# GpSimd's sine product waits for two of four scans

### What does this kernel compute?

```python
def _L0_attn_ref(x, Wk, Wv, Wo, freqs):
    v = (x @ Wv.T).astype(jnp.complex64)
    t = jnp.arange(T, dtype=jnp.float32)
    rotors = jnp.exp(1j * (t[:, None] * freqs[None, :])).astype(jnp.complex64)
    memory_trace = jnp.cumsum(v * rotors[None, :, :], axis=1)
    retrieved = jnp.real(memory_trace * jnp.conj(rotors)[None, :, :])
    return retrieved @ Wo.T

h = _L0_tok_ref(x, fside_BS_expr_values, ...)
h = h + _L0_attn_ref(_layernorm(h, axis=-1), ...)
h = h + _L0_ffn_ref(_layernorm(h, axis=-1), ...)
```

### What was edited?

GpSimd's wait ahead of the sine product asks for two scans of the chunk in place of four. The wait for `re_done` ahead of the sum is as before.

```diff
             def step(g, a, s, b, c, r, d, e):
                 if r:
-                    pool.wait_ge(scan_done, 4 * (r.c + 1))
+                    pool.wait_ge(scan_done, 4 * r.c + 2)
                     wait(pool, read_done, r.c)
                     pool.tensor_tensor(back_im[:, :, :], memory[:, r.s2, 1, :, :],
                                        w.sin[:, :, CH * r.s2:CH * (r.s2 + 1)], ALU.mult).then_inc(im_done, 1)
```

### What does the profiler show before the change?

How to read it: one execution, slowest core, us unless ns; L and a number is a source line. 1 busy time by engine, 2 the same in 40 slices (tenths; PEclk the granted TensorE clock), 3 DMA queues, 4 the chain that set the end, 5 groups by cost and what they waited for, 6 DMA issues and landing times. The chain is left out here.

```text
span 1705.9 us, 26389 instructions
## 1 busy us (share of the span) xinstructions
PE 1486.8 (87%) x8153; PEld 892.1 (52%) x8182; DVE 1378.8 (81%) x2120; ACT 1032.9 (61%) x1922; POOL 512.7 (30%) x335
## 2 busy tenths in 40 slices
PE   2599999999996699999999999988778873999998
PEld 1366666666664344444444444333333332888887
DVE  7789999999999677777777777699999997445544
ACT  4589999999996432222222222599999994433332
POOL 4388888888884000000000000123322231000000
PEclk9899999999998799999999999999999996999999
DMA  4023333222222133333333333488888743478886
GB/s 154 27 77 107 111 110 113 104 104 104 107 106 87 74 136 148 123 126 145 146 125 123 148 142 116 173 299 302 299 300 301 271 148 123 136 259 307 320 312 241
DMA packets 100441, 283.87 MB, mean 166 GB/s; under 512 B 18207, under 2 KB 36134, under 8 KB 100262
## 3 DMA queue, kind: packets, MB, share of 16 engines
q1 hardware_dynamic: 76462, 247.98, 40.4%
q0 software_dynamic: 6144, 16.79, 3.3%
q10 hardware_dynamic: 17784, 18.49, 3.1%
HBM read 143.90 MB, written 139.30 MB: 166 GB/s over the span
## 5 line engine op out<-in xcount | busy, mean ns | idle before, releaser
L901 PE MATMUL unit_ps<-x_parts,ffn 128*128 (+1 forms) x1152 | 438.7, 381 | 67.7 <-ACT hd_gate L1210 63.7
L902 PE MATMUL unit_ps<-x_parts,ffn 128*128 (+1 forms) x1152 | 437.6, 380 | 0.0
L903 PE MATMUL unit_ps<-x_parts,ffn 128*128 (+1 forms) x1152 | 437.6, 380 | 0.0
L1241 POOL TENSOR_SCALAR hd_sigq<-hd_sig 128x1024 uint16<-128x1024 f32 x96 | 100.6, 1048 | 766.3 <-ACT hd_sig L1214 558.4
L977 ACT ACTIVATE gu_up<-unit_ps 128x1024 f32<-128x1024 f32 x96 | 98.3, 1024 | 358.6 <-PE unit_ps L903 358.6
L901 PEld LDWEIGHTS unit_ps<-x_parts,ffn 128*128 128x128 f16 x1152 | 112.8, 98 | 238.7 <-ACT hd_gate L1210 81.5
L1380 PE MATMUL dn_ps<-down_weights,dn_hi 128*128 128x256 f16 x768 | 210.2, 274 | 13.1 <-DVE dn_lo L1395 12.8
L1382 PE MATMUL dn_ps<-down_weights,dn_lo 128*128 128x256 f16 x768 | 209.9, 273 | 0.0
L1381 PE MATMUL dn_ps<-down_weights,dn_hi 128*128 128x256 f16 x768 | 209.9, 273 | 0.0
L1358 ACT ACTIVATE dn_int<-x_parts,factor 128x3072 int16<-128x3072 f32 x32 | 91.3, 2856 | 178.6 <-DMA x_parts<-prod_scratch 66.9
L903 PEld LDWEIGHTS unit_ps<-x_parts,ffn 128*128 128x128 f16 x1152 | 112.9, 98 | 134.2 <-issue 1.3
(11 more groups left out here) (190 smaller groups left out, 2899.9 us busy)
## 6 DMA issues: line engine op xcount, KB each, us to landing
up_scratch<-gu_up SPq DMA_DIRECT2D x96, 512.0 KB, 2.6
prod_scratch<-hd_prod SPq DMA_DIRECT2D x72, 512.0 KB, 2.9
x_parts<-prod_scratch SPq DMA_DIRECT2D x24, 1536.0 KB, 8.7
bridge<-up_scratch SPq DMA_DIRECT2D x64, 512.0 KB, 4.0
h_scratch<-h SPq DMA_DIRECT2D x32, 512.0 KB, 2.6
x2t_scratch<-x2t SPq DMA_DIRECT2D x32, 512.0 KB, 2.7
bridge<-x2t_scratch SPq DMA_DIRECT2D x32, 512.0 KB, 3.9
hd_up_last<-up_scratch SPq DMA_DIRECT2D x32, 512.0 KB, 4.0
```

Of the source, the lines that this page charges most:

```text
L901: pe.matmul(ps[:, i * CH:(i + 1) * CH], wa, hi, start=(h == 0), stop=False)
L902: pe.matmul(ps[:, i * CH:(i + 1) * CH], wa, lo, start=False, stop=False)
L903: mm = pe.matmul(ps[:, i * CH:(i + 1) * CH], wb, hi, start=False, stop=(h == KH - 1))
```

### How long did it take before?

| what | value |
|---|---|
| median of 3 runs | 1711.22 us (1709.47 to 1712.36) |
| the profiled execution: its time, its span | 1707.69 us, 1705.9 us |
| busy in the whole span: TensorE, VectorE, ScalarE, GpSimd | 87%, 81%, 61%, 30% |
| busy from 300 to 400 us (attention, steady part): the same four | 91.96, 96.22, 95.17, 82.43 us |
| GpSimd sine product `back_im`, of 32 | 3.295 to 3.403 us, 82.8 to 552.3 us |
| GpSimd sum `read`, of 32, the same size | 2.343 to 2.363 us |
| GpSimd idle before `back_im`, released by a scan | 63.3 us in 32 waits |
| TensorE idle before the projection, released by `read` | 16.7 us in 31 waits |

### Did it help?

Run time went up by 2.2%.

The kernel became slower: 1747.14 us as the median of 4 runs (1745.06 to 1753.59), against 1710.35 us for the kernel before (1706.67 to 1712.36, 4 runs). The ratio is 1.0221, 95% interval [1.0196, 1.0247]. The span of the profiled execution went from 1705.9 to 1743.2 us, 37.3 us more.

What follows compares the result with a forecast made beforehand. ScalarE's work and its round trip to TensorE were taken to set the attention stage's period. About 2.1 us at the stage's end plus 0.7 us over all chunks gave 2.8 us saved: 1708.4 us, range 1704.0 to 1711.8.

Steps and rivals of the forecast that it cites:

- GpSimd doesn't set the pace: Attention stage, steady part: GpSimd idle 24.3 us in 20 waits from 200 to 500 us; ScalarE and TensorE's round trip make the period.
- GpSimd's product takes 3.40 us against 2.34 for the sum: Last chunk: the difference was read as time lost to VectorE's overlapping cosine product; the earlier product ends near 553.3 to 554.5.
- The earlier product gives back 0.02 to 0.05 us a chunk: Steady attention stage: perhaps regained where TensorE came slightly late to the transposes; counted as 0.7 us for all chunks.
- At the end of the stage the sum starts 1.3 to 2.2 us earlier: Last chunk: product starts after two scans, near 549.8; the sum and everything after it move earlier by as much.
- The strongest way to the other side: GpSimd's product beside the scans: each of 64 real scans grows 0.15 us, ending near 1716 us; slower by over 0.2%: 0.09.

### Why was the prediction wrong?

**The main cause.** SBUF is the memory in which the tiles lie, PSUM the one that TensorE writes. While GpSimd works on its sine product, with both inputs in SBUF, VectorE can't run an instruction that takes two inputs from SBUF, nor the tiny TENSOR_SCALAR for the mean; it is held until the product ends. With the wait for two scans the product starts within 0.05 us of the third scan in 29 of 32 chunks, is itself held behind that scan, and then holds the TENSOR_SCALAR behind it, in 30 of 32 chunks: 2259 ns in the median, against 198 before. In the last two chunks it holds the fourth scan, by 2.05 us. From 60 to 640 us all these TENSOR_SCALARs together went from 6.2 to 68.0 us. From the start of the first sine product to that of the last it took 552.3 - 82.8 = 469.5 us before and 590.1 - 81.2 = 508.9 us after, 39.4 us more or 1.27 us for each of 31 steps; the span grew by 37.3 us. With the product cut into four shorter instructions and nothing else changed the kernel took 1720.98 us, and with the product reduced to 32 of 512 columns it took 1700.72 us, against 1747.14 us for the change and some 1711 us for the kernel before. With the TENSOR_SCALAR moved behind the fourth scan, that scan was held in its place (third and fourth together 4.45 us in place of 2.4) and the kernel took 1743.78 us. With the wait for three scans the cosine product was held (3.19 us in place of 1.22) and the kernel took 1744.3 us.

The Trainium skill, page "SBUF — State Buffer", sections "SBUF: two separate sides" and "Who interferes with whom", says that VectorE and GpSimd share a pair of SBUF ports as an exclusive lock. A VectorE instruction needs the pair in a two-port mode, or with two SBUF inputs beside a GpSimd instruction that reads SBUF; whichever of the two engines starts first has the pair for its whole instruction, and the other is blocked. The traces agree: the hold ends with the product to within 0.03 us (312.65 and 312.62), and in a run that waited for three scans a lead of 0.04 us decided that the fourth scan went first. The page counts `tensor_scalar` among the operations that can take both ports; here it was held for 2 us with 4 elements per partition. No run moved an input from SBUF to PSUM and changed nothing else, so that the place of the inputs decides rests on the page and on the comparison of different instructions below.

**Why the kernel before was spared.** There the product waited for all four scans, so it started 0.05 to 0.15 us behind the start of the cosine product. That took its 1.22 us unhindered, and the product waited for it: 3.40 us in place of the 2.36 of the sum of the same size. What VectorE did next, adding TensorE's results to the residual and the embedding, and then a reduction, has at most one input in SBUF and was not held. In the last chunk, while the product ran from 552.28 to 555.68 us:

```profile
553.38 0.42 DVE L689 SCALAR_TENSOR_TENSOR h<-ps_out,h 128x256 f32<-128x256 f32 x1
...
554.76 1.21 DVE L712 TENSOR_REDUCE chunk_max<-x2t 128x1 f32<-128x1024 f32 x1
```

With GpSimd idle the same two took 0.42 us (at 563.41) and 1.22 us (at 566.27). So the wait that looked too strict placed the product beside harmless work.

**Step by step.**

- GpSimd doesn't set the pace; ScalarE's work and a round trip to TensorE do. The first half was right for the kernel before: with the product reduced to 32 columns GpSimd was busy for 207.74 of 300 us in place of 251.50, and a chunk in the middle of the stage took 14.94 us in place of 14.99. The second half is not shown, and it left out VectorE, which was as busy as ScalarE (287.79 and 286.05 us) and stood idle only 12.2 of 300 us, some 0.6 us for a chunk. A hold of 2.06 us on it could not be hidden: 0.6 us at most went into that idle time, and VectorE became the engine that sets the pace, at 298.76 of 300 us.
- GpSimd's product takes 3.40 us against 2.34 for the sum because it overlaps VectorE's cosine product: right, and this was the clue. The step that failed comes next: the forecast priced the overlap for GpSimd alone, with VectorE's instructions at their old lengths. The exclusion works both ways, and who starts first decides who pays. Before, GpSimd paid 1.0 us a chunk, and in the steady part it had idle time for it; after, VectorE paid 2.06 us on a full engine.
- The earlier product gives back 0.02 to 0.05 us a chunk, 0.7 us in all: it gave back nothing. A chunk took 1.27 us more on average.
- At the end of the stage the sum starts 1.3 to 2.2 us earlier: it started 0.2 us earlier, counted from the first scan (8.21 us against 8.42), since the product held one scan, and with it the cosine product, by 2.05 us. The residual's addition came 1.65 us earlier by the same count (14.37 against 16.02), but 1.44 us of that are the output projection's 3.72 us in place of 5.16, with a granted clock of 1.00 (2.4 GHz) over it in place of 0.71 (partly at 1.2 GHz). TensorE had stood idle 2.17 us before it, and 2.58 us in the kernel before. Why the clock differed was not followed up.
- The strongest way to the other side is that each of the 64 real scans grows by 0.15 us beside the product, to near 1716 us: the right kind of cause, with the price far too low and put on the wrong instruction. It was not a slowing by some per cent but a full stop of 2.06 us for each chunk, and the scans stayed at 1.2 us in 30 of 32 chunks.

**It could have been read from the trace of the kernel before.** Its timeline near the end of the attention stage shows VectorE's two-input instructions beside GpSimd's sum (start us, us, engine, line, operation):

```profile
539.22 2.36 POOL L472 TENSOR_TENSOR read<-back_re,back_im 128x1024 f32<-128x1024 f32 x1
539.29 3.90 DVE L159 TENSOR_TENSOR wnat<-wnat,wscale 128x1536 f32<-128x1536 f32 x1
...
543.12 1.80 DVE L823 SCALAR_TENSOR_TENSOR whalf<-wnat,wfac,whalf 128x1536 f16<-128x1536 f32 x1
...
555.81 2.34 POOL L472 TENSOR_TENSOR read<-back_re,back_im 128x1024 f32<-128x1024 f32 x1
555.89 3.88 DVE L823 SCALAR_TENSOR_TENSOR whalf<-wnat,wfac,whalf 128x1536 f16<-128x1536 f32 x1
```

The same instruction took 1.80 us with GpSimd idle and 3.88 us when it started 0.08 us behind GpSimd's sum, 2.08 us more. The product of the weights took 3.90 us, and 1.75 us in the kernel after, where nothing ran beside it. These two rows price a start of VectorE just behind GpSimd at what remains of GpSimd's instruction, some 2 us. Had that been put on each of 32 chunks, less the 0.6 us of idle time, the forecast would have been an estimated 32 x 1.4 = 45 us slower.

**The rest of the account.** In the middle of the stage the sum closes: VectorE was busy for 14.4 us of the 15.0 that a chunk took before, and with 2.06 us more that is 16.4, where a chunk took 16.35 us after. Over the whole stage there were 65.9 us of new holds (61.8 on the TENSOR_SCALAR, 4.1 on the two scans) for 37.3 us of span. VectorE's waits for TensorE's values (`ps_v`) took up 14.9 us of them: from 60 to 640 us they fell from 21.3 to 6.4. And some holds of the kernel before are gone, 6.3 us in three instructions on the weights (2.99, 3.90 and 3.88 us before; 0.96, 1.75 and 1.81 after). The split of the remaining 7.4 us was not measured.

### What carries over to other kernels?

Before a wait is loosened, list what the other engine will run in the new overlap, by where its operands lie: on VectorE, instructions with two inputs in SBUF, and a TENSOR_SCALAR from SBUF to SBUF, can't run beside a GpSimd instruction that reads SBUF, like the product and the sum here; those that take only one input from SBUF, the other from PSUM or none, ran beside it at their usual length (0.42 and 1.21 us). Look in the trace for one instruction at two lengths, above all the same form at 1.80 and 3.88 us: the difference is a hold that no list of waits shows. A long GpSimd instruction belongs beside VectorE's work on PSUM, and if it can't be put there, shorter pieces cut the hold (1747 to 1721 us here).

### What did the runs show of the hardware that was not expected?

- A held instruction counts as busy. VectorE's 298.76 of 300 us include some 37 us (18 times 2.06) in which it only waited for GpSimd.
- The size of the held instruction doesn't matter: 128x4 elements took 2.26 us, and a 128x512 scan 3.3 us, each about its own 0.2 or 1.2 us and what remained of GpSimd's instruction.
- The hold goes both ways. GpSimd's product over 128x64 took 1.28 us when it started 0.05 us behind a scan of 1.22 us, and its four quarters took 4.93 us together when VectorE's instructions came between them.
- Less than 0.1 us decides who pays. In the kernel after and with the wait for three scans, the product started 0.04 us behind a scan in the chunks shown, and that scan kept its 1.2 us while the instruction behind it was held. Where VectorE started 0.08 us behind GpSimd's sum, its instruction took 3.88 us in place of 1.80.
